# Attention with 16-bit scaled q, k and V, a turned output in four column groups, and division in batches of two tiles

**Profiler page.** One profiled execution on the slowest core, in us unless ns is written; L12 is line 12 of the kernel. 1 busy time (PEld: TensorE's weight loads), 2 busy tenths in 40 slices (PEclk: granted clock), 3 DMA queues, 4 the chain that ended last, 5 costly groups with the idle time before them and its releaser, 6 DMA issues.

```text
span 899.8 us, 19572 instructions
## 1 busy us (share of the span) xinstructions
PE 810.6 (90%) x7059; PEld 655.8 (73%) x7059; DVE 656.6 (73%) x1527; ACT 601.8 (67%) x1236; POOL 369.2 (41%) x417
## 2 busy tenths in 40 slices
PE   5999969899999989984499999999999999997993
PEld 4999956677788867763267777788777877775662
DVE  6799849977777776658167777777777777774565
ACT  1677759867566455644277777777787777775675
POOL 5378500000002230007234555566666655553666
PEclk9999989999999999997699999999999999998997
DMA  8000000000000000010000000000000000000012
GB/s 313 2 1 1 1 1 1 0 1 1 1 0 1 1 1 0 1 49 5 0 2 2 3 2 1 0 0 0 0 0 0 0 0 0 1 2 1 25 71 94
DMA packets 5816, 13.13 MB, mean 15 GB/s; under 512 B 896, under 2 KB 2048, under 8 KB 5504
## 3 DMA queue, kind: packets, MB, share of 16 engines
q1 hardware_dynamic: 5760, 12.41, 3.7%
HBM read 8.21 MB, written 4.19 MB: 14 GB/s over the span
## 4 chain that ended last, share of the span: by engine, by line
PE 16%; POOL 13%; ACT 9%; issue 8%; DVE 5%; POOLq 1%; ACTq 0%; DVEq 0%
PE ps L1573 2%; PE ps L1491 2%; PE ps L1512 2%; ACT prob L1226 2%; POOL z L1087 2%; POOL rs L1078 2%; PE ps L1650 2%; PE ps L1546 2%; POOL X L1114 2%; POOL V L1101 2%; POOL x L1089 2%; ACT probT L1235 2%; ACT z L1207 2%; POOL V L1103 1%; PE ps L1640 1%
## 5 line engine op out<-in xcount | busy, mean ns | idle before, releaser
L688 PE MATMUL ps<-Hhi,WX 128*128 128x512 f32 (+2 forms) x460 | 153.1, 398 | 10.3 <-ACT go_l L732 5.7
L1226 ACT ACTIVATE prob<-ps,negmax 128x256 f32<-128x256 f32 x256 | 100.6, 488 | 24.1 <-DVE negmax L1356 24.1
L688 PEld LDWEIGHTS ps<-Hhi,WX 128*128 128x128 f32 x460 | 87.4, 190 | 35.3 <-ACT go_l L732 12.2
L732 ACT ACTIVATE l_room<-ps,bias 128x512 f32<-128x512 f32 (+2 forms) x98 | 65.9, 673 | 64.7 <-PE ps L688 62.6
L1364 DVE TENSOR_TENSOR probT<-ps,probT 128x512 f16<-128x512 f32 x128 | 82.4, 686 | 35.3 <-ACT probT L1235 35.3
L797 POOL TENSOR_TENSOR Hsum<-Hhi,Hlo 128x512 f32<-128x512 f32 x12 | 18.6, 1574 | 200.8 <-DVE Hlo L785 200.8
L1356 DVE TENSOR_REDUCE negmax<-ps 128x4 f32<-128x1024 f32 x64 | 78.2, 1221 | 23.3 <-PE ps L1546 22.5
L688 PE MATMUL ps<-Hlo,WX 128*128 128x512 f32 (+2 forms) x230 | 90.6, 394 | 0.0
L688 PE MATMUL ps<-hhi_l,WH 128*128 128x512 f32 (+2 forms) x256 | 75.3, 396 | 7.1 <-DVE hhi_l L783 7.1
L1573 PEld LDWEIGHTS ps<-V,probT 128*128 128x128 f16 x2560 | 70.9, 96 | 14.0 <-issue 9.0
L1573 PE MATMUL ps<-V,probT 128*128 128x33 bf16 x2560 | 76.1, 178 | 5.3 <-DVE probT L1364 4.3
(11 more groups left out here) (198 smaller groups left out, 2137.0 us busy)
## 6 DMA issues: line engine op xcount, KB each, us to landing
X<-in_x SPq DMA_DIRECT2D x8, 512.0 KB, 7.8
out<-res SPq DMA_DIRECT2D x16, 256.0 KB, 2.0
W_raw<-in_Wih SPq DMA_DIRECT2D x1, 1024.0 KB, 11.9
W_raw<-in_Whh SPq DMA_DIRECT2D x1, 1024.0 KB, 13.2
l_room<-in_rows SPq DMA_DIRECT2D x1, 576.0 KB, 3.4
adjT<-in_adjT SPq DMA_DIRECT2D x1, 256.0 KB, 2.7
adj_sb<-in_adj SPq DMA_DIRECT2D x1, 256.0 KB, 4.0
l_room<-in_W SPq DMA_DIRECT2D x2, 128.0 KB, 3.5
```

Of the source, the lines that this page charges most:

```text
L688: return nc.tensor.matmul(ps[:, 4 * L + g, 0:N], W[:, w, p - 1, g * P:(g + 1) * P], v, start=start, stop=stop)
L732: a = nc.scalar.activation(buf[dst[g]][:, L, 0:N], ps[:, 4 * L + g, 0:N], ACT.Tanh if g == G else ACT.Sigmoid, bias=bias[:, 4 * (p - 1) + ...
L1226: last = nc.scalar.activation(prob[:, s % 2, h, :], scores(s)[:, h, :], ACT.Exp, bias=negmax[:, s % 2, h:h + 1])
```

**Old kernel.**

- median of 3 runs: 904.74 us (904.56 to 905.38)
- profiled execution, its own time: 901.64 us
- span of its profile: 899.8 us
- busy over the span: PE, PEld, DVE, ACT, POOL: 810.6, 655.8, 656.6, 601.8, 369.2 us
- products of `weigh_v`, L1573, x2560: 76.1 us busy, mean 178 ns
- products of q and k, L1546, x256 of three forms: 49.3, 35.8, 35.5 us
- exponentials, L1226, x256: 100.6 us, mean 488 ns
- row maxima, L1356, x64: 78.2 us, mean 1221 ns
- low part of the turned probabilities, L1364, x128: 82.4 us, mean 686 ns
- rs on POOL, L1078, x32: 32.6 us, mean 1018 ns

**Task.**

```python
h = maximum(layernorm(x), 0)
x = x + L0(h, adj)                      # graph convolutions and LSTMs
h = maximum(layernorm(x), 0)
# L1(h):
x1 = relu(layernorm((L_norm @ h) @ Wc + bc) * g1 + be1) + h
q, k, v = x1 @ Wq, x1 @ Wk, x1 @ Wv     # 4 heads of 32
scores = q @ k.T / sqrt(32)             # -1e9 where adj <= 0
attn = softmax(scores, axis=-1)
o = (attn @ v) @ Wo + bo
x2 = layernorm(x1 + o) * g2 + be2
m = gelu(x2 @ W1 + b1) @ W2 + b2
x = x + layernorm(x2 + m) * g3 + be3
```

**Patch.**

- q, k and V are multiplied by powers of two, found in the stage before from the weights, and held as two float16 parts each. Small VectorE instructions and three TensorE products between the turns of units 7, 9, 11 and 13 find them. The exponentials undo the scale; so does a further VectorE instruction on the row maxima, and Wo.
- `weigh_v` has V as weights (32 columns, one head) and the turned probabilities as the moving side (128 columns). The four heads write to four groups of 32 partitions, so the output is made turned. Another 16 products for each tile, with ones as weights, make the denominators, repeated over the 32 partitions of a head.
- VectorE divides once for two tiles: a reciprocal and a product on 128x256, where there were a reciprocal on 128x4 and a product on 128x128 for each tile.
- The turn of the output, ScalarE's copy of it, and GpSimd's split of V are gone. TensorE makes the next unit's convolution behind the second half of tile 1's scores and no longer ahead of it.

```diff
+                    def bound_x1():
+
+                        dve.wait_ge(l1_loaded, 8 * 16)
+                        for n, r in enumerate((G1, BE1)):
+                            nc.vector.scalar_tensor_tensor(x1_bound[:, n, :], rows[0:1, r, :], -1.0, rows[0:1, r, :],
+                                                           ALU.mult, ALU.max).then_inc(scaled, 1)
+                        wqkv = l1_room[:, 10 * D:13 * D]
+                        nc.vector.scalar_tensor_tensor(abs_w[:], wqkv, -1.0, wqkv, ALU.mult, ALU.max)
+                        dve.wait_ge(scaled, 2)
+                        nc.vector.tensor_scalar(x1_bound[:, 0, :], x1_bound[:, 0, :], 1.0, LN_BOUND, ALU.add,
+                                                ALU.mult).then_inc(scaled, 1)
+                        dve.wait_ge(scaled, 3)
+                        nc.vector.tensor_tensor(x1_bound[:, 2, :], x1_bound[:, 0, :], x1_bound[:, 1, :],
+                                                ALU.add).then_inc(scaled, 1)
+
+                    def bound_column():
+                        dve.wait_ge(bound_mm, 1)
+                        nc.vector.tensor_copy(x1_bound_c[:], ps[:, PS_BOUND, 0:1]).then_inc(scaled, 1)
+
+                    def bound_qkv():
+                        dve.wait_ge(bound_mm, 2)
+                        nc.vector.tensor_reduce(qkv_bound[:], ps[0:1, PS_BOUND, D:4 * D].rearrange(
+                            "p (n d) -> p n d", d=D), AX.X, ALU.max).then_inc(scaled, 1)
+
+                    def power_of_two(x, y, n):
+
+                        dve.wait_ge(scaled, n)
+                        nc.vector.tensor_scalar(halves[:, 0, :], x, ONE_BIT, None, ALU.mult).then_inc(scaled, 1)
+                        dve.wait_ge(scaled, n + 1)
+                        nc.vector.tensor_tensor(halves[:, 1, :], halves[:, 0, :], x, ALU.subtract).then_inc(scaled, 1)
+                        dve.wait_ge(scaled, n + 2)
+                        nc.vector.tensor_tensor(y, halves[:, 0, :], halves[:, 1, :], ALU.subtract).then_inc(scaled, 1)
+                        dve.wait_ge(scaled, n + 3)
+
+                    def make_scales():
+
+
+                        dve.wait_ge(bound_mm, 3)
+                        nc.vector.tensor_scalar(twice[:], ps[:, PS_BOUND + 1, 0:3], 2.0, LEAST, ALU.mult,
+                                                ALU.max).then_inc(scaled, 1)
+                        power_of_two(twice[:], ceil2[:], 7)
+                        nc.vector.reciprocal(inverse[:], ceil2[:]).then_inc(scaled, 1)
+                        nc.vector.tensor_tensor(unscale[:, 0:1], ceil2[:, 0:1], ceil2[:, 1:2], ALU.mult)
+                        nc.vector.tensor_scalar(unscale[:, 1:2], ceil2[:, 2:3], 1.0 / F16_TOP, None,
+                                                ALU.mult).then_inc(scaled, 1)
+                        power_of_two(inverse[:], floor2[:], 12)
+                        nc.vector.tensor_scalar(unscale[:, 0:1], unscale[:, 0:1], F16_TOP ** -2, None, ALU.mult)
+                        nc.vector.tensor_scalar(scale3[:], floor2[:], F16_TOP, None, ALU.mult)
+                        nc.vector.tensor_scalar(q_scale[:], floor2[:, 0:1], SCALE * F16_TOP, None, ALU.mult)
+                        nc.vector.tensor_scalar(Wo, Wo, unscale[:, 1:2], None, ALU.mult).then_inc(scaled, 1)
...
+                        if unit == 7:
+                            bound_x1()
+                        if unit == 9:
+                            bound_column()
+                        if unit == 11:
+                            bound_qkv()
+                        if unit == 13:
+                            make_scales()
...
+                        if unit == 9:
+                            pe.wait_ge(scaled, 4)
+                            nc.tensor.matmul(ps[:, PS_BOUND, 0:1], x1_bound[:, 2, :], ones[0:1, 0:1], start=True,
+                                             stop=True).then_inc(bound_mm, 1)
+                        if unit == 11:
+                            pe.wait_ge(scaled, 5)
+                            nc.tensor.matmul(ps[0:1, PS_BOUND, D:4 * D], x1_bound_c[:], abs_w[:], start=True,
+                                             stop=True).then_inc(bound_mm, 1)
+                        if unit == 13:
+                            pe.wait_ge(scaled, 6)
+                            nc.tensor.matmul(ps[:, PS_BOUND + 1, 0:3], ones[0:1, :], qkv_bound[:], start=True,
+                                             stop=True).then_inc(bound_mm, 1)
...
-            q = [sb(f"q_{n}", [P, UW], F32R, ctx) for n in ("hi", "lo")]
-            k_ = [sb(f"k_{n}", [P, UW], F32R, ctx) for n in ("hi", "lo")]
-            V3 = sb("V3", [P, 2, 3, UT, HEADS, HD + 1], BF16, ctx)
-            vrest = sb("vrest", [P, UT, HEADS, HD], F32, ctx)
+            q = [sb(f"q_{n}", [P, UW], F16, ctx) for n in ("hi", "lo")]
+            k_ = [sb(f"k_{n}", [P, UW], F16, ctx) for n in ("hi", "lo")]
+            V2 = sb("V2", [P, 2, 2, UT, HEADS, HD], F16, ctx)
+            raw_max = sb("raw_max", [P, 2, HEADS], F32, ctx)
-            rden = sb("rden", [P, HEADS], F32, ctx)
-            o_sb = sb("o_sb", [P, UT, D], F32, ctx)
+            ones16 = sb("ones16", [P, HD], F16, ctx)
+            rden = sb("rden", [P, T], F32, ctx)
...
-                    def split_v(unit, par):
-                        parts = [V3[:, par, n, :, :, 0:HD].rearrange("p a h c -> p (a h) c") for n in range(3)]
-                        rest = vrest[:].rearrange("p a h c -> p (a h) c")
-                        zeros = zero[:].unsqueeze(1).broadcast_to([P, UT * HEADS, HD])
-                        pool.wait_ge(v_rest.sem, v_rest.done(unit))
-                        nc.gpsimd.tensor_tensor(parts[1], rest, zeros, ALU.add).then_inc(v_2.sem, 1)
-                        pool.wait_ge(v_2.sem, v_2.done(unit))
-                        nc.gpsimd.tensor_tensor(parts[2], rest, parts[1], ALU.subtract).then_inc(v_3.sem, 1)
-
...
                     def qkv(unit, par):
                         act.wait_ge(q_mm.sem, q_mm.done(unit))
-                        nc.scalar.activation(q[0][:], ps[:, 0, :], ACT.Copy, scale=SCALE).then_inc(q_hi.sem, 1)
+                        nc.scalar.activation(q[0][:], ps[:, 0, :], ACT.Copy, scale=q_scale[:]).then_inc(q_hi.sem, 1)
                         act.wait_ge(k_mm.sem, k_mm.done(unit))
-                        nc.scalar.activation(k_[0][:], ps[:, 1, :], ACT.Copy).then_inc(k_hi.sem, 1)
+                        nc.scalar.activation(k_[0][:], ps[:, 1, :], ACT.Copy, scale=scale3[:, 1:2]).then_inc(k_hi.sem, 1)
                         act.wait_ge(v_mm.sem, v_mm.done(unit))
                         act.wait_ge(o_mm.sem, o_mm.done(unit - 2))
-                        nc.scalar.activation(V3[:, par, 0, :, :, 0:HD].rearrange("p a h c -> p (a h) c"),
-                                             ps[:, PS_G, :].rearrange("p (a c) -> p a c", c=HD),
-                                             ACT.Copy).then_inc(v_1.sem, 1)
+                        nc.scalar.activation(V2[:, par, 0, :, :, :].rearrange("p a h c -> p (a h) c"),
+                                             ps[:, PS_G, :].rearrange("p (a c) -> p a c", c=HD), ACT.Copy,
+                                             scale=scale3[:, 2:3]).then_inc(v_hi.sem, 1)
 
                     def exps(unit, s):
                         act.wait_ge(max_made.sem, max_made.done(unit, s + 1))
                         act.wait_ge(pT_mm.sem, pT_mm.done(unit, 2 * (s - 1)))
                         for h in range(HEADS):
                             last = nc.scalar.activation(prob[:, s % 2, h, :], scores(s)[:, h, :], ACT.Exp,
-                                                        bias=negmax[:, s % 2, h:h + 1])
+                                                        bias=negmax[:, s % 2, h:h + 1], scale=unscale[:, 0:1])
...
                     def qkv(unit, par):
                         dve.wait_ge(q_hi.sem, q_hi.done(unit))
-                        nc.vector.scalar_tensor_tensor(q[1][:], ps[:, 0, :], SCALE, q[0][:].bitcast(F32), ALU.mult,
+                        nc.vector.scalar_tensor_tensor(q[1][:], ps[:, 0, :], q_scale[:], q[0][:], ALU.mult,
                                                        ALU.subtract).then_inc(q_lo.sem, 1)
                         dve.wait_ge(k_hi.sem, k_hi.done(unit))
-                        nc.vector.tensor_tensor(k_[1][:], ps[:, 1, :], k_[0][:].bitcast(F32),
-                                                ALU.subtract).then_inc(k_lo.sem, 1)
-                        dve.wait_ge(v_1.sem, v_1.done(unit))
-                        dve.wait_ge(v_3.sem, v_3.done(unit - 1))
-                        nc.vector.tensor_tensor(vrest[:].rearrange("p a h c -> p (a h) c"),
-                                                ps[:, PS_G, :].rearrange("p (a c) -> p a c", c=HD),
-                                                V3[:, par, 0, :, :, 0:HD].rearrange("p a h c -> p (a h) c"),
```

(144 more changed lines are left out.)

4 lines of the change are left out of this document (removed).

**Estimate beforehand.** TensorE was the limit before; after, a loop of waits through VectorE: 21.8 us, plus 3.4 division, 0.5 maxima, less 0.2 scores, about 25.4. Over some 15 units +33: 904.7 + 33 = 938. Predicted 937 us, 912 to 954.

**Outcome.** New time over old: 1.0946, so slower.

| | before | after |
|---|---|---|
| median | 904.65 us (899.73 to 905.38, 4 runs) | 988.83 us (987.76 to 990.82, 4 runs) |
| ratio | | 1.0946 (1.0903 to 1.0988) |
| span of the profile | 899.8 us | 987.0 us |
| first to last start of the small row-max step (before: of the row maxima) | 453.9 to 810.1 us | 463.6 to 894.1 us |
| granted TensorE clock over that stretch | 1.00 | 0.91 |

The kernel became 84 us slower. In the profiles, whose spans are 87 us apart, the first row maxima start 8.4 us later (462.35 against 453.92), the attention's steady part takes 74 us more (430.5 against 356.2), and the remaining 4.5 us come out at the tail.

What follows compares the result with a forecast made beforehand.

Steps and rivals of the forecast that it cites:

- a unit of 25.4 us: Attention: the loop's length after the change, 2.2 us more for each of some 15 units, +33 us.
- the loop: Attention: VectorE's waits for scores, convolution and ScalarE's probabilities, once around about 21.8 us before, 1.4 hidden under TensorE.
- TensorE's relief: Attention: no output turn (0.7 us a unit), column groups side by side; TensorE at 20.5 to 21.5 us, from 22.84.
- The price of a long reciprocal: VectorE's division: 6.3 ns for each further element, so about 1.76 us for one of 256.
- The division's share of the loop: VectorE's division: the long reciprocals lie inside the loop, which grows by 3.4 us a unit for it.
- The way around the loop: Attention: through VectorE's moments, GpSimd and ScalarE's normalisation, ahead of its probabilities; about 25.4 us around after the change.
- The moved convolution: TensorE's convolution behind one more half of scores: VectorE waits more than 0.64 us; loop grows by nothing or little else.
- The second instruction on the maxima: VectorE in attention: four small instructions add 0.65 us a unit, 0.5 of it in the loop.
- The stage before: Stage ahead of the attention: finding the scales costs about 2 us, offset by some 2 at the ends.

**Why the direction was right and the size wrong.**

The main cause of the 84 us is the division. Two reciprocals of 128x256 in each unit take 1.75 us each, 56 us in all, where sixty-four of 128x4 had taken 11. Left out of the changed kernel (copies in their place), they gave back 41.6 us, 988.8 to 947.2; added alone to the kernel before, they cost 42.7, 902.1 to 944.8. A part of the 41.6 came by way of TensorE's clock, which rose with the shorter loop from 0.91 to 0.94: at a clock of 1.00 a unit took 24.4 us without the reciprocals and 26.7 to 27.0 with them. With both the reciprocals and the scaling left out the kernel took 932.7, still 3.6% above the kernel before. The second cause is that clock itself: with TensorE kept busy in its longest wait by products that nobody reads, the changed kernel took 969.5 us, 19 less.

The prediction was 937 us, 912 to 954, slower with a chance of 0.83. It came from a unit of 25.4 us, 2.2 more than before. Units of the changed kernel took 27.4 to 29.0 us, and 26.7 to 27.0 with TensorE kept busy and its clock at 1.00 throughout. So 1.3 to 1.6 us of the miss in a unit lie in the loop at the full clock, and another 0.4 to 2.3 in the clock. Step by step:

- **TensorE's relief**: the four column groups would run side by side, and TensorE would be busy for 20.5 to 21.5 us of a unit. Right in kind: the 40 products of a tile take 0.67 us from first start to the next operation, where they had taken about 1.0, though at its lower clock TensorE was busy for 22.2 us in the unit from 654.85 us. Twenty products of 256 columns in a row took 2.36 us, so 24 of 128 columns, one after the other, would take 1.4 by this estimate, and they took 0.34, four times less for four groups. The Trainium skill, "TensorE: Matmul & The Clock Gate", section "Why this matters for your kernels", gives 2.38 times for three column tiles of 32 with 512 columns; four groups gave more here. None of it shows in the time: with reciprocals and scaling left out, a unit at the full clock took 23.8 us, against 23.2 before, and TensorE waited for VectorE.
- **The price of a long reciprocal**, 1.76 us from rows with 4 and 64 elements: 1.75 measured. That VectorE's idle time would not take it in was right too: two such reciprocals added to each unit of the kernel before put 3.5 us into about 5 idle ones, and three quarters came out, 2.4 us in a unit at the full clock.
- **The division's share of the loop** was put at 3.4 us a unit, though VectorE's own sum in the prediction gives only 2.5 (3.5 and 0.84, less 1.84), and it does not say which of the short divisions lie outside the loop. Copies in place of the reciprocals gave back 41.6 us, 2.6 a unit; what the longer products cost in the loop was not measured.
- **The way around the loop** failed. The prediction led it over VectorE, GpSimd and ScalarE's normalisation, and took TensorE to follow with room. The chain of waits of the changed kernel goes from the low part of tile 0's probabilities through TensorE: V product, turn of tile 1, scores, output projection, and only then VectorE's y, its sum of projection and x1. VectorE waited 1.26 us there, and 19.5 us in all, where the kernel before had waited 5.0 and that at two places only. TensorE got into the loop here by its lower clock: kept busy, it left VectorE 2.6 us of these waits.
- **TensorE's clock** was left out altogether, and is the largest missing term. A wait of 2.5 us came ahead of the V product of tile 0; behind it the granted clock was 0.69 over 5.5 us, the turn took 1.59 us and not 1.09, the projection 1.70 and not 1.16. With TensorE kept busy through that wait, its clock from 465 to 890 us was 0.98 and not 0.91, and the kernel took the 969.5 us named above.
- **The moved convolution** was put at "nothing or little else". It cost about 10 us: put back ahead, the kernel took 978.2. VectorE takes its result before the maxima of tile 1, so these, and the exponentials behind them, wait until TensorE has made it. Of the 10 us only some 3 to 4 are that wait (0.2 us in each unit at the same clock); the rest went with the clock, as four of twelve units were granted 0.88 and, with the convolution put back, one.
- **The second instruction on the maxima** was put at 0.65 us a unit. It took 25.5 us in all, 1.6 a unit, as in 12 of the 16 units one of four stood behind GpSimd's sum for 1.1 us. Without it, and without the scale of the exponentials, the kernel took 975.8 us, 13 less; what each of the two gave is not shown.
- **The stage before** was put at 2 us. The attention's first operation started 6.5 us later (433.2 against 426.7). TensorE stood 7.7 us for the first bound, which VectorE made behind twelve statistics of the layer norm and an operation on the graph matrix that took 3.75 us, where it had taken 1.30; GpSimd's sums ran beside most of it. That they slowed it is not shown, and no run left this stage out.

The single effects, 42, 13, 10, 19 and 6.5, sum to about 90 and not 84, and they are not independent: a shorter loop also raised TensorE's clock (0.94 with the reciprocals left out, 0.91 with them), so the clock's share is counted in several of them. No run takes all of them out at once; how far they overlap, and whether anything else is left, stays open.

**What to carry to other kernels.**

Batching a division saves instructions, not elements: where the denominators are repeated over 32 partitions and laid along the free axis, two reciprocals of 4 elements in a lane become one of 256, and it costs by the element. Idle time of an engine with a fixed order is little room: three quarters of what was put into it here came out. Follow the loop through every engine that takes part, the relieved one too. And when the limit moves away from TensorE, look at the clock granted behind its new waits, and price the work there at the lower one.

**What was not expected of the hardware.**

- The exponential over 128x256 with its scale read from a tile took 576 ns, with the scale left at one 490 (488 before); the float16 copies of q took 0.69 us with such a scale, where the copies before, with a fixed scale and a 32-bit result, had taken 0.60, both in the first unit.
- A VectorE instruction on four elements took 1.14 us when GpSimd's sum of 128x512 had started 0.15 us ahead of it, and 0.23 otherwise; the two ended within 0.02 us of each other.
- Twenty useless products in each unit but the last made the changed kernel 19 us faster.
